# Weights and the first activations cast by the DMA on their way into SBUF, in an attention and feed-forward kernel on eight cores

**Profiler page.** One profiled execution on the slowest core, in us unless ns is written; L12 is line 12 of the kernel. 1 busy time (PEld: TensorE's weight loads), 2 busy tenths in 40 slices (PEclk: granted clock), 3 DMA queues, 4 the chain that ended last, 5 costly groups with the idle time before them and its releaser, 6 DMA issues.

```text
span 1722.8 us, 24013 instructions; the slowest of 8 cores (1708.9 to 1722.8 us)
## 1 busy us (share of the span) xinstructions
PE 1607.4 (93%) x7247; PEld 725.9 (42%) x7394; DVE 987.2 (57%) x1170; ACT 725.7 (42%) x823; POOL 330.8 (19%) x284
## 2 busy tenths in 40 slices
PE   5675699899999999999999999999999999999998
PEld 2232344344444444444444444444444444444443
DVE  3964777366774687466764657545864556612212
ACT  3662556134551265423561355421664245611412
POOL 0003164253442522242310411001100000000000
PEclk9888899899999999999999999999999999999999
DMA  8979699787997979878886968756655645354931
GB/s 246 258 223 300 208 241 285 253 239 234 282 280 241 268 241 261 249 239 279 238 238 198 267 193 248 207 183 198 208 153 179 168 149 183 123 159 124 288 126 49
DMA packets 173999, 374.95 MB, mean 218 GB/s; under 512 B 68403, under 2 KB 68404, under 8 KB 173876
## 3 DMA queue, kind: packets, MB, share of 16 engines
q1 hardware_dynamic: 165812, 351.40, 67.7%
q0 software_dynamic: 8064, 22.02, 4.9%
HBM read 320.93 MB, written 46.14 MB: 213 GB/s over the span
## 4 chain that ended last, share of the span: by engine, by line
PE 78%; DMA 8%; ACT 5%; issue 3%; SPq 3%; DVE 2%; POOL 1%; another core or an unknown queue 0%; ACTq 0%; DVEq 0%; POOLq 0%
PE C_ps L723 16%; PE D_ps L723 15%; PE A_ps L691 10%; PE D_ps L832 7%; PE C_ps L832 7%; PE C_ps L808 6%; PE D_ps L808 6%; PE B_ps L691 5%; DMA pst<-wu 3%; ACT junk L958 1%; SPq L490 1%; DMA wo_s<-ring 1%; DMA xy<-x 1%; PE B_ps L768 1%; ACT L995 1%
## 5 line engine op out<-in xcount | busy, mean ns | idle before, releaser
L723 PE MATMUL C_ps<-y1T,wg_buf 128*128 128x512 bf16 x1510 | 362.6, 381 | 11.1 <-ACT sgb L995 9.8
L723 PE MATMUL D_ps<-y1T,wu_buf 128*128 128x512 bf16 x1501 | 361.8, 381 | 3.8 <-POOL wu_buf L631 2.0
L1132 DVE TENSOR_TENSOR hbuf<-D_ps,sgb 128x512 bf16<-128x512 f32 x192 | 130.4, 682 | 202.0 <-PE D_ps L723 113.4
L995 ACT ACTIVATE sgb<-C_ps,cv_sb 128x512 bf16<-128x512 f32 x192 | 129.1, 687 | 250.6 <-PE C_ps L723 229.7
L723 PEld LDWEIGHTS C_ps<-y1T,wg_buf 128*128 128x128 bf16 x1536 | 149.9, 98 | 196.0 <-issue 19.6
L723 PEld LDWEIGHTS D_ps<-y1T,wu_buf 128*128 128x128 bf16 x1536 | 150.9, 98 | 185.5 <-issue 6.2
L958 ACT ACTIVATE junk<-work,stat 128x1024 bf16<-128x1024 f32 x60 | 68.8, 1147 | 362.2 <-DVE stat L1117 229.1
L691 PE MATMUL A_ps<-xT,wq_buf 128*128 128x512 bf16 x880 | 201.7, 379 | 0.8
L631 POOL CAST wu_buf<-pst 128x1024 bf16<-128x1024 int32 x96 | 131.7, 1394 | 332.2 <-PE D_ps L723 288.4
L832 PE MATMUL C_ps<-ring,hbuf 128*128 128x512 bf16 x609 | 183.3, 381 | 4.3 <-DMA ring<-wd_s 3.5
L832 PE MATMUL D_ps<-ring,hbuf 128*128 128x512 bf16 x614 | 184.3, 381 | 0.5
(11 more groups left out here) (138 smaller groups left out, 1522.9 us busy)
## 6 DMA issues: line engine op xcount, KB each, us to landing
pst<-wu SPq DMA_DIRECT2D x96, 512.0 KB, 7.9
pst<-wd SPq DMA_DIRECT2D x96, 512.0 KB, 5.4
wq_buf<-wq_s SPq DMA_DIRECT2D x84, 512.0 KB, 5.4
wg_buf<-wg_s SPq DMA_DIRECT2D x80, 512.0 KB, 4.9
ring<-wo_s SPq DMA_DIRECT2D x112, 256.0 KB, 3.2
wu_buf<-wu_s SPq DMA_DIRECT2D x48, 512.0 KB, 5.0
ring<-wd_s SPq DMA_DIRECT2D x72, 256.0 KB, 3.1
pst<-wg SPq DMA_DIRECT2D x32, 512.0 KB, 7.5
```

Of the source, the lines that this page charges most:

```text
L723: m = t.matmul(ps[:, U % 2 * 512:U % 2 * 512 + 512], wbuf[:, woff + ki * 128:woff + (ki + 1) * 128], y1T[:, ki * ST:(ki + 1) * ST], start= ...
L995: s.activation(sgb[U % 4][:], C_ps[:, U % 2 * 512:U % 2 * 512 + 512], AF.Silu, scale=cvap("inv127")).then_inc(a_sil, 1)
L1132: v.tensor_tensor(hbuf[:, a * ST:(a + 1) * ST], D_ps[:, U % 2 * 512:U % 2 * 512 + 512], sgb[U % 4][:], OP.mult).then_inc(v_h, 1)
```

**Old kernel.**

| what | value |
|---|---|
| median of 3 runs | 1718.9 us |
| profiled execution, its span | 1722.8 us, slowest of 8 cores (1708.9 to 1722.8 us) |
| PE busy | 1607.4 us (93%) |
| DVE busy | 987.2 us (57%) |
| ACT busy | 725.7 us (42%) |
| POOL busy | 330.8 us (19%) |
| hardware DMA queue (q1) | 351.40 MB, 67.7% of the 16 engines' span |
| software DMA queue (q0) | 22.02 MB, 4.9% |

**Task.**

```
# x: 16 x 2048 x 1024 f32; H = 16 heads of 64; phi(z) = elu(z) + 1
q, k, v = split(x @ w_qkv)                    # w_qkv: 1024 x 3072 f32
q, k = phi(q), phi(k)
for decay in (sigmoid(alpha), sigmoid(beta)): # one decay per head
    run_kv = scan(k * v);  run_k = scan(k)    # out[t] = decay * out[t-1] + in[t]
    outs += [q * run_kv / sum_over_head(q * run_k)]
x = layernorm(x + concat(outs) @ w_out)       # w_out: 2048 x 1024 f32
h = silu(x @ (w_gate / 127).T) * (x @ (w_up / 127).T)   # int32, 3072 x 1024
x = layernorm(x + h @ (w_down / 127).T)       # int32, 1024 x 3072
```

**Patch.** Casting transfers in place of stages and casts.

Each f32 or int32 weight goes from HBM straight into its bf16 slot by a DMA that casts, issued by GpSimd in the order in which TensorE takes the weights; the activations of block 0 likewise go into `xy`. The stages, the casts on ScalarE and GpSimd, and the cast of block 0 on VectorE go. A gate, up or q/k/v weight is one transfer of 1 MB read, an output or down weight one of 512 KB. SyncE still stores each bf16 weight at the same point of its order, and loads the copies as before; it and TensorE now wait for the landing of the casting transfer instead of the engine's cast. A casting transfer waits until TensorE is done with what was in its slot, and until that has been stored where it is stored.

```diff
--- before.py
+++ after.py
...
-    pst = sb("pst", 4 * 1024, I32)
+    fbuf = sb("fbuf", 8 * 1024, BF16)
...
+    def ring_landed(eng, n):
+
+        eng.wait_ge((c_ring if is_cast(n) else s_ring)[n % NR], ring_loads(n))
+
+    def gu_landed(eng, kind, M):
+
+        if kind == "g":
+            done = c_wg if gu_cast(kind, M) else s_wg
+        else:
+            done = c_wu if gu_cast(kind, M) else s_wu
+        eng.wait_ge(done[M % 3], gu_loads(kind, M))
+
+    def wq_landed(eng, idx, t):
+
+        if idx < NPR:
+            eng.wait_ge(c_wq[t], 16 * (idx + 1))
+        else:
+            eng.wait_ge(s_wq[t], 16 * (idx - 3))
+
+    def wq_stored(eng, i):
+
+        eng.wait_ge(st_wq[i % 3], 16 * (i // 3 + 1))
+
+    def gu_kept(eng, kind, m):
+
+        M = (g_last(m) if kind == "g" else u_last(m)) * NCK + m
+        eng.wait_ge((st_wg if kind == "g" else st_wu)[m % 3],
+                    gu_stores(kind, M))
 
     def ring_stored(eng, n):
 
-        kind, sg, h2, i = ring_source(n)
-        if is_stored(n) and kind == "w":
-            eng.wait_ge(st_wo[(h2 * NJ + i) // 2], 16)
-        elif is_stored(n):
-            eng.wait_ge(st_wd[h2 * NCK + i], 16)
+        if is_stored(n):
+            eng.wait_ge(st_ring[store_head(n) % NR], ring_stores(n))
+
+    def wo_kept(eng, i):
+
+        ring_stored(eng, w_step(0, i // NJ, i % NJ))
+
+    def wd_kept(eng, i):
+
+        ring_stored(eng, n_step(d_last(i), i // NCK, i % NCK))
 
...
-        def stage_a(i):
-
-            if i >= 3:
-                s.wait_ge(a_cast, i - 2)
-            for half in range(2):
-                src = (wq_in[i][:, half * 1024:half * 1024 + 1024] if i < 12
-                       else wo_in[2 * (i - 12) + half])
-                s.dma_start(out=ast(i)[:, half * 1024:half * 1024 + 1024],
-                            in_=src).then_inc(s_ast[i % 3], 16)
-
-        def stage_p(n):
-
-            if n >= len(TILES):
-                return
-            if n >= 4:
-                s.wait_ge(g_cast, n - 3)
-            kind, M, a = TILES[n]
-            if kind == "d":
-                src = wd_in[a]
-            else:
-                src = (wg_in if kind == "g" else wu_in)[M % NCK][
-                    :, a * 1024:a * 1024 + 1024]
-            s.dma_start(out=pst[:, n % 4 * 1024:n % 4 * 1024 + 1024],
-                        in_=src).then_inc(s_pst[n % 4], 16)
-
-        def fill_a(i):
-
-            s.wait_ge(a_cast, i + 1)
-            if i < 12:
-                t = i % 3
-                s.dma_start(out=wq_s[i],
-                            in_=wq_buf[:, t * 2048:(t + 1) * 2048]).then_inc(
-                                st_wq[i], 16)
-            else:
-                n = 2 * (i - 12)
-                s.dma_start(
-                    out=wo_s[n:n + 2].rearrange("s p f -> p s f"),
-                    in_=ring[:, n % NR * 1024:(n % NR + 2) * 1024].rearrange(
-                        "p (s f) -> p s f", s=2)).then_inc(st_wo[n // 2], 16)
-            if i + 3 < 20:
-                stage_a(i + 3)
-
-        def fill_p(n):
-
-            s.wait_ge(g_cast, n + 1)
-            stage_p(n + 4)
+        def store_wq(i):
+
+            wq_landed(s, i // 3, i % 3)
+            s.dma_start(out=wq_s[i],
+                        in_=wq_buf[:, i % 3 * 2048:(i % 3 + 1) * 2048]).then_inc(
+                            st_wq[i % 3], 16)
+
+        def store_wo(n):
+
+            for k in (n, n + 1):
+                ring_landed(s, k)
+            s.dma_start(
+                out=wo_s[n:n + 2].rearrange("s p f -> p s f"),
+                in_=ring[:, n % NR * 1024:(n % NR + 2) * 1024].rearrange(
+                    "p (s f) -> p s f", s=2)).then_inc(st_ring[n % NR], 16)
 
...
                 if gu_cast(kind, M):
-                    for a in range(2):
-                        fill_p(TILE_NO[kind, M, a])
                     if gu_stored(kind, M):
-                        s.dma_start(out=src[m], in_=here).then_inc(st[m], 16)
+                        gu_landed(s, kind, M)
+                        s.dma_start(out=src[m], in_=here).then_inc(st[slot], 16)
                 else:
-                    s.wait_ge(st[m], 16)
+                    gu_kept(s, kind, m)
                     if gu_stored(kind, M - 3):
-                        s.wait_ge(st[(M - 3) % NCK], 16)
+                        gu_kept(s, kind, (M - 3) % NCK)
...
-        stage_a(0)
-        for c in range(NCH):
-            s.dma_start(out=work[:, c * DM:(c + 1) * DM],
-                        in_=x_in[0, c * 128:c * 128 + 128, :]).then_inc(
-                            s_x0[c], 16)
-        stage_a(1)
-        stage_a(2)
-        for i in range(9):
-            fill_a(i)
-        for i in range(9, 13):
-            fill_a(i)
-        load_wq(NPR, 0)
-        fill_a(13)
-        load_wq(NPR, 1)
-        load_wq(NPR, 2)
-        for n in range(4):
-            stage_p(n)
-        for i in range(14, 18):
-            fill_a(i)
+        for i in range(12):
+            store_wq(i)
+        for t in range(3):
+            load_wq(NPR, t)
+        for n in range(0, 2 * NR, 2):
+            store_wo(n)
...
+        def cast_x0():
+            for c in range(NCH):
+                g.dma_start(out=xy[0][:, c * DM:(c + 1) * DM],
+                            in_=x_in[0, c * 128:c * 128 + 128, :]).then_inc(
+                                s_x0[c], 16)
+
+        def cast_wq(i):
+            pr, t = divmod(i, 3)
+            if pr:
+                g.wait_ge((p_k, p_q, p_v)[t], pr)
+                wq_stored(g, i - 3)
+            g.dma_start(out=wq_buf[:, t * 2048:(t + 1) * 2048],
+                        in_=wq_in[i]).then_inc(c_wq[t], 16)
 
         def cast_gu(M):
-            for kind, _, a in gu_tiles(M):
-                used, st, buf = ((p_g, st_wg, wg_buf) if kind == "g"
-                                 else (p_u, st_wu, wu_buf))
+            slot = M % 3
+            for kind, buf, src, used, done in (
+                    ("g", wg_buf, wg_in, p_g, c_wg),
+                    ("u", wu_buf, wu_in, p_u, c_wu)):
+                if not gu_cast(kind, M):
+                    continue
                 if M >= 3:
                     g.wait_ge(used, 2 * (M - 2))
                     if gu_stored(kind, M - 3):
-                        g.wait_ge(st[(M - 3) % NCK], 16)
-                o = M % 3 * 2048 + a * 1024
-                cast(TILE_NO[kind, M, a], buf[:, o:o + 1024])
-
-        def cast_d(sg, i):
-            n = n_step(sg, 0, 0) + i
-            g.wait_ge(p_ring, n - NR + 1)
-            ring_stored(g, n - NR)
-            cast(TILE_NO["d", sg, i],
-                 ring[:, n % NR * 1024:(n % NR + 1) * 1024])
+                        gu_kept(g, kind, (M - 3) % NCK)
+                g.dma_start(out=buf[:, slot * 2048:(slot + 1) * 2048],
+                            in_=src[M % NCK]).then_inc(done[slot], 16)
+
+        def cast_ring(n):
+            if not is_cast(n):
+                return
+            kind, sg, h2, i = ring_source(n)
+            if n >= NR:
+                g.wait_ge(p_ring, n - NR + 1)
+                ring_stored(g, n - NR)
+            src = wo_in[h2 * NJ + i] if kind == "w" else wd_in[h2 * NCK + i]
+            g.dma_start(out=ring[:, n % NR * 1024:(n % NR + 1) * 1024],
+                        in_=src).then_inc(c_ring[n % NR], 16)
 
...
-        g.wait_ge(v_q, 2)
+        cast_x0()
+        for i in range(6):
+            cast_wq(i)
         cast_x(1)
+        for i in range(6, 9):
+            cast_wq(i)
+        for n in range(NR):
+            cast_ring(n)
+        for i in range(9, 12):
+            cast_wq(i)
         for M in range(3):
             cast_gu(M)
-        for sg in range(NSG):
-            for M in range(NCK * sg + 3, min(NCK * sg + 15, NCK * NSG)):
-                cast_gu(M)
-                if sg == 0 and M == 5:
+        for n in range(NR, 2 * NR):
+            cast_ring(n)
+        for kind, sg, a, b in steps("", PE_CY, PE_END):
+            if kind == "w":
+                for j in range(6 if sg == 0 and a == 0 else 0, NJ):
+                    cast_ring(w_step(sg, a, j) + NR)
+            elif kind == "n":
+                for m in range(6 * b, 6 * b + 6):
+                    if n_step(sg, a, m) + NR < NSTEP:
+                        cast_ring(n_step(sg, a, m) + NR)
+            elif kind == "g" and a % 2 == 1:
+                M = sg * NCK + a // 2 + 3
+                if M < NSG * NCK:
+                    cast_gu(M)
+                if sg == 0 and a == 5:
                     cast_x(2)
-                if sg and M == NCK * sg + 4:
+                if sg and a == 3:
                     store_out(sg - 1)
                     if sg + 2 < NSG:
                         cast_x(sg + 2)
-            for i in range(N_STEPS):
-                if sg <= d_last(i):
-                    cast_d(sg, i)
...
-            if kind == "cq":
-                pr, t = divmod(a, 3)
-                if pr:
-                    s.wait_ge((p_k, p_q, p_v)[t], pr)
```

(147 more changed lines are left out.)

**Outcome.** The kernel now needs 3.4% more time.

The kernel took 1778.7 us (median of 4 runs) where the one before took 1721.2 us: a ratio of 1.0337, 95% interval [1.0313, 1.0362], 58 us slower.

What follows compares the result with a forecast made beforehand. From about 220 us TensorE sets the pace with DMA engines nearly as full, so a cast tile's DMA cost decides. Sum: 1719 + 102 (DMA) + 30 (prologue) - 10 (removed casts) + 20 (clock) = about 1860 us, 80% range 1740 to 1980.

Steps and rivals of the forecast that it cites:

- the price of a cast: Casting weight loads: a 512 KB tile takes 2.8 us of the DMA engines against 1.6 us plain, about 1.15 us more.
- strongest way to the other side: A cast costs the DMA engines what a plain load does and the earlier prologue start shows: about 1705 us; no separate chance.
- the largest term of the sum: First four cycles of about 200 us after the prologue: 102 us of extra DMA time for casting tiles doesn't fit.
- The idle times: First four cycles after the prologue: DMA engines were idle some 29, 28, 33 and 28 us, room for extra DMA time.
- The start: Prologue: needs 50 us more DMA time and loses some 30 us; removed casts and staging waits give back about 10.
- The 20 us for a lower clock after waits: Stalled TensorE drops to a lower clock, as in the prologue, priced at 20 us.
- Slower by over 2%: Whole kernel: the changed kernel is slower by over 2%, given a chance of 0.77.

**Why it got slower, and why the prediction had the sign right and the size wrong.**

**The main cause.** The DMA transposes and the casting loads now run side by side from two queues and lengthen each other, beyond what the weight slots give as lead. With plain copies in place of the transposes the changed kernel took 1699 us instead of 1778, the kernel before 1711 instead of 1720. So the change gains some 12 us by itself (0.9880 / 0.9947 = 0.993), and its meeting with the transposes costs about 70 us. On core 7 the first four transposes of x took 40.5 us to issue instead of 10.9, the first four of y1 20.4 instead of 8.1. A casting load of an up weight landed after 22.1 us beside those of x, against a median of 8.3 us in the whole run, and after 9.3 us beside the plain copies. Later in the changed kernel, when few or no weights are cast any more, from 1130 us on, four transposes took 5.5 to 6.5 us, about what they took there before the change (5.4 to 7.6 us). Before, transposes and weight loads went through one queue, in the order in which SyncE issued them, and up to four staged tiles waited behind the slots.

The Trainium skill ("DMA: Bandwidth & Descriptors", section "Queues, rings and completion order") says that each DMA engine takes turns between the queues that have work, packet by packet. No run here shows the turns themselves. The trace fits them in this much: from 264 to 305 us both queues had work, for 74.6% and 52.4% of the engines' time, and the transfers of both were slow.

**The lost read-ahead is what lets it through to TensorE.** With 14 ring slots instead of 6 the time was 1739 us, with 5 gate and up slots instead of 3 it was 1744 us, with 10 and 4 it was 1732 us: 46 of the 58 us come back, with every cast and every transpose in place. The waits that remained in that last run, 31.9 us on the slowest core, were for the transposes of x. The kernel before, with its casts still on engines but its stages filled only when the slot is free, lost 25 us, and its transposes stayed at 5.4 to 11.1 us a set: a short lead costs time, but doesn't slow the transposes. So neither alone makes the loss: with the short lead but plain copies in place of the transposes the changed kernel had only 5.4 us of waits for DMA after 180 us, and a longer lead hides most of the delay.

**The step that failed: the price of a cast.** The prediction took a casting load of 512 KB for 2.8 us of the DMA engines, against 1.6 us for a plain one, by dividing the software queue's 30.8% of the 36 us from 1228 us on by four. But four output stores of 512 KB, which GpSimd issues too, went through that queue in the same stretch:

```profile
out<-work POOLq DMA_DIRECT2D x4, 512.0 KB, 8.2
...
xy<-x POOLq DMA_DIRECT2D x4, 256.0 KB, 15.3
```

The 3.15 MB show it: four stores make 2.10 MB and four casts, counted by the 256 KB that each writes, 1.05 MB; the note ahead of the prediction that casting transfers are counted by what they read and write was wrong with it. A stretch of the kernel before without stores, 220 to 300 us, has the true price (queue: packets, MB, share; issues):

```profile
q0 software_dynamic: 576, 1.05, 8.5%
...
xy<-x POOLq DMA_DIRECT2D x4, 256.0 KB, 12.4
```

8.5% of 80 us is 6.8 us for four casts, 1.7 us each: about what a plain load costs. The whole changed kernel agrees: its software queue was at work for 31.2% of 1776.9 us, 554 us, for casts of 296 tiles of 512 KB and 28 stores of that size, 1.7 us each. The prediction's strongest way to the other side, that a cast costs what a plain load does, had this price right and its time, 1705 us, wrong. With the price falls the largest term of the sum, 102 us of DMA time that would not fit: the DMA share after was 0.85 in 450 to 600 us and 0.83 in 600 to 750 us, not the 1 that a shortage would show; it passed 1 in 220 to 300 us, where transposes of x run. The idle times that the term was worked out against, 29, 28, 33 and 28 us a cycle, can't be had from the stretches shown with it; on core 0 the three cycles from 372 us on had 26, 30 and 37 us. What the sum put at nothing took the term's place: the second queue beside the transposes, and the lead lost with the stages from 220 us on.

**The start.** The prediction let it lose 20 us in sum. It gained: the first gate matmul came 13 us earlier on core 0 and 10 us earlier on core 7, although a weight load can't start there before its slot is stored and free. What gave it, the casts that ScalarE and VectorE no longer do or the earlier loads, wasn't tried apart.

**The clock.** The 20 us for a lower clock after waits were about right. After the 11.0 us wait for x on core 7 the granted clock was 0.50, its 1.2 GHz level, from 316 to 320 us, and 1.00 again, 2.4 GHz, from 324 us on. On that core it was 0.965 on average, and 0.979 before, and TensorE was busy for 1630.4 us instead of 1609.8 with the same 7394 matmuls. Most of these 21 us lie where it waited: the gate matmuls into `C_ps` were busy for 370.4 us instead of 364.5, those of the down projection into `C_ps` and `D_ps` for 382.7 instead of 371.2.

**Right for the wrong reason.** Slower by over 2% was the likeliest case and came true by luck, 58 us instead of 141. Of the mechanisms that the prediction summed, the dear cast wasn't there, the start went the other way, only the lower clock held, and the transposes weren't in it at all.

**What stays open.** The copies in place of the transposes also free SyncE sooner, so these runs don't part two ways in which a slow transpose hurts: by the DMA engines, which it shares with the casts, and by SyncE, which issues its next loads only behind it. The casts of down weights from 366 to 388 us, 11.1 us from issue to landing instead of the usual 6.1, are issued by GpSimd and point to the first; the late copies of gate and down weights (29.9 us of waits), which SyncE loads, may be either. Nor was it tried whether plain loads on a second queue would meet the transposes in the same way, or whether it is the transposing or its small packets that does it (2925 of 3764 packets were under 512 B in 264 to 305 us). Why transposes and casts together move so little is open too.

**What to carry to other kernels.**

Before loads are moved to another DMA queue, look for what else uses the DMA engines at those times, transposes above all: here the order within one queue was a schedule, and two queues undid it. When a stage goes, count its tiles as lead, and give its room to the slots: here 16 KB per partition, put into slots, brought 46 of 58 us back. And a queue's share of time is a price only after everything that went through the queue has been listed, with its bytes.

**What the hardware showed that was not expected.**

- A casting load from f32 or int32 to bf16 costs the DMA engines what a plain load of the same source costs: 1.7 us for 512 KB read, against 1.6 us. In the changed kernel without transposes, TensorE ran for 21.89 of the 22 us from 348 us on with the weights of the down projection coming that way, at a DMA share of 1.03.
- DMA transposes beside casting loads: up to 40.5 us on core 7 for four that took at most 10.9 us when all weight loads shared their queue. The DMA engines moved a mean of 101 GB/s in that time, or about 165 GB/s with casts counted by what they read.
- The cores differ with the same program: with 10 and 4 slots one ended at 1688.4 us and another at 1726.7 us, and waits for one or two transposes of x make 30 of these 38 us. Nor is it a matter of the core: the first of the two ended between 1682.1 and 1719.0 us in six runs.
